# The reciprocal deviations of four window tiles: ScalarE's square root and VectorE's reciprocal in place of GpSimd's power

## The chip, the cores and the metric

The kernel runs on the eight cores of one Trainium2 chip, one program on all of them. Times are device microseconds of the slowest core. A core has TensorE (PE, matrix products), VectorE (DVE), ScalarE (ACT, functions by table), GpSimd (POOL) and queues of transfers (DMA) that SyncE (SP) issues here. The engines run beside each other and wait for one another by semaphores; each works off its own list of instructions strictly in order.

## The reference

The input is 32 images of 128 channels and 28 by 28 pixels. A block of two binarised 3x3 convolutions with batch normalisations (over all 32 images) and a residual comes first, then every image is a sequence of 784 tokens with 128 channels, and two sublayers follow, each on tokens normalised over the channels:

```python
x = _L0_conv_ref(x, w1, w2, gamma1, beta1, gamma2, beta2)
t = _to_tokens(x)
t = t + _L1_attn_ref(_ln_t(t), Wt, Wx, bh, Wa, ba)   # banded additive attention, tanh scores, softmax
t = t + _L1_ffn_ref(_ln_t(t), router_w, w1, b1, w2, b2)   # 8 experts, top 2, gelu

def _ln_t(v, eps=1e-05):
    m = jnp.mean(v, axis=-1, keepdims=True)
    s = jnp.var(v, axis=-1, keepdims=True)
    return (v - m) / jnp.sqrt(s + eps)
```

The change is about `1 / sqrt(s + eps)` of the first `_ln_t`, for the first half of the tokens.

## The kernel before

Each core computes the convolutions of all 32 images (every core needs the statistics of the batch) and then attention and experts for its own four images. The convolution part lasts to about 127 us. What follows is cut into steps with a name and two numbers; `ORDER` is one long list of steps, written out by hand, and every engine walks through the same list and issues its own part of each step (`staged`). So the place of a step in the list sets where its instructions stand in the queue of its engine, and engines meet at semaphores alone.

The tokens of the attention are worked in two halves (the first number, b = 0 or 1) for four images (the second number, j). For the first half:

- `turn_windows 0 j` (PE): four windows of 128 tokens of image j are turned and centred into a PSUM bank of its own. The bank of image 0 is used again by `turn_windows 1 0`, which therefore waits for the semaphore `s_xw`, that is, until `normalise 0 0` has read it.
- `square_windows 0 j` (ACT) squares the bank; `window_sum 0 j` and `window_var 0 j` (DVE) make mean square plus 1e-5, 128x4 numbers.
- `window_rstd 0 j` (POOL) raises that to the power -0.5; `normalise 0 j` (DVE) multiplies the bank with it.
- `spread_rstd 0 0` (PE, 32 small products, waits for the deviations of all four images) spreads the numbers over the units, `keep_rstd 0 0` (ACT) copies them out of PSUM, `scale_queries 0 0` and `scale_keys 0 0` (DVE) scale queries and keys with them, `put_queries 0 0` (ACT) copies queries back to PSUM.
- `add 0 p` (DVE, POOL for p = 2 and 5), `tanh 0 p` (ACT), `score 0 p` (PE), eight times, and then the softmax.
- `high_w1` (ACT) and `low_w1` (POOL) split the first expert weights; the split is first needed by `keep_warm 0 0`, a run of 20 products whose results nobody reads.

On PE the order is `turn_windows 0 0` to `0 3`, `queries 0 0`, `keys 0 0`, `turn_windows 1 0`, `spread_rstd 0 0`, `turn_windows 1 1` and so on. The functions that ScalarE uses are Copy, Square, Identity, Tanh, Exp and Gelu. In the program of before it has a table load at its start, and three more from about 180 us on, for Gelu, Exp and Gelu.

Of the kernel before, what the change touches and what calls it, by code (L numbers as in the profile page):

```python
# [103 lines left out]


ORDER = """
    batch_norm 0 0, scale_w1 0 0, scale_w2 0 0, window_rstd 0 0, batch_norm 0 1, batch_norm 0 2, batch_norm 0 3,
    batch_norm 1 0, batch_norm 1 1, batch_norm 1 2, turn_windows 0 0, turn_windows 0 1, turn_windows 0 2, clip 0
    0, clip 0 1, clip 0 2, clip 0 3, window_rstd 0 1, clip 1 0, clip 1 1, clip 1 2, window_sum 0 0, window_rstd
    0 2, window_rstd 0 3, window_var 0 0, clip 1 3, window_sum 0 1, window_var 0 1, turn_windows 0 3, window_sum  # L110
    0 2, window_sum 0 3, window_var 0 2, window_var 0 3, queries 0 0, keys 0 0, normalise 0 0, square_windows 0
    0, normalise 0 1, normalise 0 2, turn_windows 1 0, normalise 0 3, batch_norm 1 3, window_sum 1 0,
    scale_queries 0 0, scale_keys 0 0, add 0 0, square_windows 0 1, square_windows 0 2, square_windows 0 3,
    high_w1 0 0, low_w1 0 0, add 0 1, square_windows 1 0, add 0 2, add 0 3, add 0 4, keep_rstd 0 0, put_queries
    0 0, add 0 5, add 0 6, square_windows 1 1, add 0 7, window_sum 1 1, window_var 1 0, spread_rstd 0 0,
    square_windows 1 2, window_var 1 1, window_sum 1 2, window_sum 1 3, square_windows 1 3, turn_windows 1 1,
    window_var 1 2, window_var 1 3, turn_windows 1 2, window_rstd 1 0, normalise 1 0, normalise 1 1, tanh 0 0,
    tanh 0 1, normalise 1 2, turn_windows 1 3, band 0 0, keep_warm 0 0, tanh 0 2, tanh 0 3, score 0 0, score 0
    1, band 0 1, score 0 2, band_max 0 0, score 0 3, queries 1 0, band_max 0 1, tanh 0 4, tanh 0 5, tanh 0 6,
    tanh 0 7, score 0 4, score 0 5, score 0 6, subtract_max 0 0, score 0 7, keep_scores 0 0, band 0 2, exp 0 0,  # L120
    subtract_max 0 1, sum 0 0, band 0 3, exp 0 1, inverse 0 0, divide 0 0, scale_queries 1 0, scale_keys 1 0,
    turn_scores 0 0, sum 0 1, keys 1 0, window_rstd 1 1, keep_rstd 1 0, spread_rstd 1 0, window_rstd 1 2,
    window_rstd 1 3, put_queries 1 0, add 1 0, add 1 1, inverse 0 1, band_max 0 2, widen 0 0, band_max 0 3,
    high_w2 0 0, keep_probs 0 0, divide 0 1, turn_probs 0 0, normalise 1 3, add_values 0 0, tanh 1 0, tanh 1 1,
    tanh 1 2, add 1 2, keep_warm 0 1, weigh_values 0 0, score 1 0, add 1 3, widen 0 1, add 1 4, square_t1 0 0,
    score 1 1, t1_sum 0 0, tanh 1 3, tanh 1 4, turn_t1 0 0, t1_var 0 0, score 1 2, add 1 5, turn_probs 0 1,
    score 1 3, tanh 1 5, tanh 1 6, add 1 6, score 1 4, t1_rstd 0 0, t1_normalise 0 0, add 1 7, low_x2 0 0,
    residual 0 0, logit_sum 0 0, top 0 0, subtract_max 0 2, top_index 0 0, turn_x2 0 0, add_values 0 1, low_w2 0
    0, gap 0 0, score 1 5, score 1 6, logits 0 0, subtract_max 0 3, chosen 0 0, weigh_values 0 1, sum 0 2, score
    1 7, tilt 0 0, turn_t1 0 1, turn_weights 0 0, up 0 0, up 0 1, weights 0 0, sum 0 3, round_weights 0 0,  # L130
    rest_weights 0 0, t1_sum 0 1, inverse 0 2, divide 0 2, inverse 0 3, turn_scores 1 0, high_x2 0 0, t1_var 0
    1, band 1 0, keep_probs 0 1, up 0 2, t1_normalise 0 1, tanh 1 7, turn_x2 0 1, band_max 1 0, divide 0 3, exp
    0 2, subtract_max 1 0, gate 0 0, keep_scores 1 0, exp 0 3, low_x2 0 1, residual 0 1, turn_probs 0 2,
    copy_weights 0 0, up 0 3, up 0 4, logit_sum 0 1, top 0 1, logits 0 1, square_t1 0 1, top_index 0 1,
    weigh_values 0 2, router_halves 0 0, keep_weights 0 0, gap 0 1, gelu 0 0, gelu 0 1, chosen 0 1, gelu 0 2,
    high_x2 0 1, up 0 5, tilt 0 1, up 0 6, keep_probs 0 2, up 0 7, gelu 0 3, gate 0 1, down 0 0, gelu 0 4,
    add_values 0 2, gelu 0 5, weights 0 1, turn_t1 0 2, up 1 0, high_t1 0 2, copy_weights 0 1, weigh 0 0, low_t1
    0 2, gelu 0 6, round_weights 0 1, weigh 0 1, rest_weights 0 1, down 0 1, weigh 0 2, weigh 0 3, square_t1 0
    2, t1_sum 0 2, gelu 0 7, keep_weights 0 1, gelu 1 0, exp 1 0, high_x2 0 2, weigh 0 4, t1_var 0 2, weigh 0 5,
    turn_weights 0 1, t1_normalise 0 2, weigh 0 6, weigh 0 7, down 0 2, down 0 3, gelu 1 1, down 0 4, sum 1 0,  # L140
    low_x2 0 2, inverse 1 0, residual 0 2, down 0 5, logit_sum 0 2, keep_probs 0 3, finish 0 0, gelu 1 2, gelu 1
    3, up 1 1, top 0 2, turn_x2 0 2, turn_probs 0 3, divide 1 0, top_index 0 2, gate 0 2, high_t1 0 3, gap 0 2,
    gelu 1 4, gelu 1 5, down 0 6, down 0 7, add_values 0 3, chosen 0 2, logits 0 2, weigh 1 0, tilt 0 2, low_t1
    0 3, weights 0 2, weigh 1 1, up 1 2, up 1 3, square_t1 0 3, weigh_values 0 3, round_weights 0 2, weigh 1 2,
    rest_weights 0 2, copy_weights 0 2, weigh 1 3, t1_rstd 0 1, t1_sum 0 3, gelu 1 6, up 1 4, up 1 5, t1_var 0
    3, weigh 1 4, t1_normalise 0 3, weigh 1 5, low_x2 0 3, down 1 0, turn_t1 0 3, up 1 6, keep_weights 0 2, down
    1 1, gelu 1 7, residual 0 3, turn_weights 0 2, up 1 7, up 2 0, gelu 2 0, gelu 2 1, down 1 2, high_x2 0 3,
    down 1 3, weigh 1 6, logit_sum 0 3, up 2 1, top 0 3, turn_x2 0 3, gelu 2 2, add_values 1 0, up 2 2, widen 0
    2, widen 0 3, keep_probs 1 0, turn_probs 1 0, up 2 3, logits 0 3, top_index 0 3, gap 0 3, gelu 2 3,
    weigh_values 1 0, weigh 1 7, up 2 4, low_t1 1 0, high_t1 1 0, down 1 4, up 2 5, gelu 2 4, gate 0 3, down 1  # L150
    5, chosen 0 3, turn_t1 1 0, tilt 0 3, weigh 2 0, up 2 6, weigh 2 1, gelu 2 5, weights 0 3, t1_sum 1 0, down
    1 6, round_weights 0 3, square_t1 1 0, t1_var 1 0, down 1 7, copy_weights 0 3, rest_weights 0 3, gelu 2 6,
    turn_weights 0 3, finish 1 0, up 2 7, up 3 0, t1_normalise 1 0, turn_probs 1 1, weigh 2 2, weigh 2 3,
    turn_x2 1 0, down 2 0, low_product 2 1, low_x2 1 0, t1_rstd 0 2, high_product 2 1, down 2 1, residual 1 0,
    weigh 2 4, keep_weights 0 3, up 3 1, logit_sum 1 0, weigh 2 5, top 1 0, add_values 1 1, keep_probs 1 1,
# [1434 lines left out]
```

## Time and profile before

| | |
|---|---|
| time, median of 3 runs | 281.94 us (281.83 to 282.13) |
| profiled execution, its time | 283.85 us |
| profiled execution, span of the slowest core (core 5) | 282.1 us |
| spans of the eight cores | 276.4 to 282.1 us |
| PE, DVE, ACT, POOL busy (core 5) | 252.2, 243.6, 208.4, 56.1 us |
| idle of POOL before its four and four `window_rstd` (L705) | 7.5 us |
| idle of PE before its scores, for tanh (L1447) | 6.4 us |
| chain that ended last, by engine | PE 37%, DVE 27%, ACT 15%, issue 11%, DMA 8%, POOL 1% |

Rows give the line of the program, the engine, the operation, output and input tiles (`arena` is one large tile that most data lies in) and their shapes. An idle time in brackets is that of the engine before the row, with what ended it. Consecutive equal instructions stand in one row with a count (x2); their common length is then shorter than count times one, since an engine starts the next a little before the last has ended. L1156 is `window_sum`, L1159 `window_var`, L1153 `clip`, L1162 `normalise`, L705 `window_rstd`, L844 `square_windows`, L831 `high_w1`, L850 `keep_rstd`, L853 `put_queries`, L1170 `scale_queries`, L529 `add`, L1402 `turn_windows`, L1424 `keys`, L1436 `spread_rstd`, L1206 the softmax's reciprocal, L1287 the products with the token weights.

### The profile page before, as it was taken

To read this page: it belongs to the slowest core of one execution; us is meant where nothing else is said; L and a number is where in the kernel's file an instruction comes from. 1 tells how busy PE (TensorE), PEld (TensorE's weight loads), DVE (VectorE), ACT (ScalarE), POOL (GpSimd) and SP (SyncE) were. 2 spreads that over 40 slices of the span, in tenths; PEclk is the share of its full clock that TensorE was granted. 3 is DMA by queue.
4 is the path that set the end of the run, shared out by engine and by line. 5 is a ranking of instruction groups with operands and counts; after the bars stand their busy time and mean duration, and the time that the engine had idled before them with its cause. 6 is when DMAs were issued, how large, how long until landed. Compare 5 with 4: busy or idle time off the path is not lost.

```text
span 282.1 us, 5088 instructions; the slowest of 8 cores (276.4 to 282.1 us)
## 1 busy us (share of the span) xinstructions
PE 252.2 (89%) x1681; PEld 150.8 (53%) x1681; DVE 243.6 (86%) x610; ACT 208.4 (74%) x386; POOL 56.1 (20%) x76
## 2 busy tenths in 40 slices
PE   5799999997999999978876677799995999999995
PEld 2455555564666555646621433466663766666552
DVE  1489999998899999979899999898885789999784
ACT  1259999891589999998598589769754576867761
POOL 7000000005000000004855665321151030110000
PEclk9999999999999999999999999999998899999999
DMA  6999999300000000000000000062466527165360
GB/s 159 301 329 318 334 321 311 79 3 0 0 2 2 0 2 0 0 5 0 3 0 0 2 0 0 5 228 67 166 48 210 174 88 249 66 203 173 146 230 28
DMA packets 12202, 30.00 MB, mean 106 GB/s; under 512 B 2216, under 2 KB 6032, under 8 KB 12176
## 3 DMA queue, kind: packets, MB, share of 16 engines
q1 hardware_dynamic: 12176, 29.69, 33.8%
q8 instruction: 13, 0.21, 0.3%
q14 instruction: 13, 0.11, 0.2%
HBM read 27.98 MB, written 1.71 MB: 105 GB/s over the span
## 4 chain that ended last, share of the span: by engine, by line
PE 37%; DVE 27%; ACT 15%; issue 11%; DMA 8%; POOL 1%; SPq 0%; DVEq 0%; ACTq 0%; POOLq 0%
PE psX L1559 9%; ACT arena L857 6%; DMA arena<-in_x_dram 4%; DVE arena L969 3%; DMA arena<-token_weights 3%; ACT arena L755 3%; PE psW L1348 3%; DVE arena L1079 3%; PE psA L1348 2%; PE psF L1348 2%; DVE arena L1066 2%; DVE arena L1087 2%; DVE arena L959 2%; PE psA L1534 2%; DVE arena L960 2%
## 5 line engine op out<-in xcount | busy, mean ns | idle before, releaser
L755 ACT ACTIVATE arena<-arena 128x784 bf16<-128x784 f32 (+1 forms) x51 | 43.2, 847 | 0.3
L1287 DVE TENSOR_TENSOR arena<-arena 128x392 f32<-128x392 f32 x64 | 35.2, 578 | 3.2 <-DMA arena<-token_weights 2.7
L1559 PE MATMUL psX<-arena,w2f 128*128 128x392 f32 x92 | 36.5, 494 | 0.2 <-DVE arena L1287 0.2
L751 ACT ACTIVATE arena<-arena 128x784 f16<-128x784 f32 (+1 forms) x34 | 27.5, 810 | 0.4
L1348 PE MATMUL psA<-arena 128*128 128x392 f16 (+2 forms) x144 | 24.8, 325 | 2.5 <-DVE arena L969 2.0
L1348 PE MATMUL psW<-arena 128*128 128x392 f16 (+2 forms) x144 | 24.7, 325 | 1.5 <-DVE arena L969 1.5
L857 ACT ACTIVATE arena<-arena,bh 128x1568 f32<-128x1568 f32 x16 | 24.5, 1592 | 1.6 <-DVE arena L529 1.6
L1348 PE MATMUL psX<-arena 128*128 128x392 f16 (+2 forms) x144 | 24.7, 325 | 0.4 <-DVE arena L969 0.4
L1348 PE MATMUL psF<-arena 128*128 128x392 f16 (+2 forms) x144 | 24.7, 325 | 0.0
L671 POOL TENSOR_TENSOR bnv<-bnv,neg_half 128x1 f32<-128x1 f32 x2 | 1.2, 577 | 113.8 <-DVE bnv L1042 113.8
L927 ACT ACTIVATE arena<-psA,rwT 128x392 f32<-128x392 f32 x32 | 18.6, 580 | 5.1 <-PE psA L1536 5.1
L927 ACT ACTIVATE arena<-psX,rwT 128x392 f32<-128x392 f32 x32 | 18.7, 586 | 4.1 <-PE psX L1536 4.0
L726 POOL TENSOR_TENSOR arena<-arena,neg_half 98x4 f32<-98x4 f32 x8 | 8.6, 1079 | 64.5 <-DVE arena L1225 64.5
L1348 PEld LDWEIGHTS psA<-arena 128*128 128x128 f16 x144 | 13.7, 97 | 12.9 <-issue 1.8
L1348 PEld LDWEIGHTS psW<-arena 128*128 128x128 f16 x144 | 14.0, 98 | 11.2 <-DVE arena L969 1.9
L1447 PE MATMUL psF<-arena,wa 128*32 128x392 f32 x128 | 13.9, 504 | 6.4 <-ACT arena L857 6.4
L1348 PEld LDWEIGHTS psX<-arena 128*128 128x128 f16 x144 | 14.0, 98 | 10.0 <-DVE arena L969 0.8
L1559 PEld LDWEIGHTS psX<-arena,w2f 128*128 128x128 f32 x92 | 16.4, 190 | 5.1 <-DVE arena L1287 0.6
L1348 PEld LDWEIGHTS psF<-arena 128*128 128x128 f16 x144 | 13.8, 98 | 9.8 <-DVE arena L969 0.7
L969 DVE TENSOR_TENSOR arena<-arena 128x784 f16<-128x784 f16 x31 | 17.6, 568 | 0.6
L1079 DVE SCALAR_TENSOR_TENSOR arena<-arena 128x784 f32<-128x784 f32 x16 | 15.5, 970 | 1.0 <-ACT arena L745 0.9
L745 ACT ACTIVATE arena<-psA 128x784 f32<-128x784 f32 x8 | 6.6, 824 | 12.1 <-PE psA L1348 11.8
(228 smaller groups left out, 606.7 us busy)
## 6 DMA issues: line engine op xcount, KB each, us to landing
arena<-token_weights SPq DMA_DIRECT2D x16, 784.0 KB, 6.6
arena<-in_x_dram SPq DMA_DIRECT2D x15, 784.0 KB, 18.7
out_dram<-arena SPq DMA_DIRECT2D x7, 196.0 KB, 6.7
arena<-in_L_conv_w_dram SPq DMA_DIRECT2D x2, 576.0 KB, 11.5
w1f<-in_L_ffn_w_dram SPq DMA_DIRECT2D x1, 512.0 KB, 16.7
w2f<-in_L_ffn_w_dram SPq DMA_DIRECT2D x1, 512.0 KB, 17.2
arena<-in_x_dram SPq DMA_DIRECT2D x1, 420.0 KB, 7.0
arena<-in_x_dram SPq DMA_DIRECT2D x1, 364.0 KB, 8.8
```

Of the source, the lines that this page charges most:

```text
L726: g_.tensor_tensor(rstd2[:, n % 2, :], lvar2[:, n % 2, :], neg_half[0:TOK, 0:LT], ALU.pow).then_inc(s_rstd2, 1)
L745: a_.activation(halves_of(rounded[:, g % 2, :])[:, h0:h1], conv_ps[g % SLOTS_A][:, h0:h1, 0:HALF], ACT.Copy, scale=1.0 / HIGH, bias=ROUND_ ...
L751: a_.activation(halves_of(conv1[:, 2 * g + 1, :])[:, h0:h1], halves_of(rounded[:, g % 2, :])[:, h0:h1], ACT.Copy, bias=-ROUND_EVEN, accum_ ...
L755: return a_.activation(squares, v, ACT.Square, accum_out=sums[:, 1, n:n + 1])
L857: a_.activation(v, v, ACT.Tanh, bias=bh4[:, 0:1]).then_inc(s_tanh, 1)
L927: a_.activation(hidden[:, v % HIDDEN_RING, :], up[v % 2][:, 0:HALF], ACT.Gelu, bias=rwT[:, 1, j:j + 1], scale=1.0 / W_SCALE).then_inc(s_ge ...
L969: v_.tensor_tensor(pads[:, n % PAD_RING, :], bits[:, g % 2, 0:T], bits[:, g % 2, T:], ALU.add).then_inc(s_padok, 1)
L1079: v_.scalar_tensor_tensor(xres[:, n, :], rounded[:, g % 2, :], ROUND_EVEN, xres[:, n, :], ALU.subtract, ALU.add, accum_out=sums[:, 0, at:a ...
L1287: v_.tensor_tensor(weighed[:, v % WEIGHED_RING, :], hidden[:, v % HIDDEN_RING, :], spread[:, b % SPREAD_RING, j * HALF:(j + 1) * HALF], AL ...
L1348: ins = mm(rows_of(dst[:, b, 0:HALF])[:, r0 - b * ROWS:r1 - b * ROWS, c0:c1], cw[:, c, k * P:(k + 1) * P], signs[:, r0 + down:r1 + down, c ...
L1447: ins = mm(psF[COLS * c:COLS * (c + 1), 0, 0:HALF], w_, h[:, (BLOCKS * b + j) % RING, at_:at_ + HALF], start=(j == 0), stop=(j == BLOCKS - 1))
L1559: mm(acc[:, 0:HALF], w2f[:, j, :], weighed[:, v % WEIGHED_RING, :], start=False, stop=(j == EXPERTS - 1)).then_inc(s_down, 1)
```

## The change

The four steps `window_rstd 0 j` leave the list. In their place `window_std 0 j` takes the square root on ScalarE and `window_inverse 0 j` its reciprocal on VectorE. The four `window_rstd 1 j` stay on GpSimd. ScalarE's Sqrt stands in another table than Tanh, so the program also calls Sqrt once on one column at its start, and Tanh once on one column in a new step `load_tanh 0 0`, behind the four roots.

```diff
+        table = sb("table", [P, 1])
+        s_std = sem("window_std_ready")
+        s_table = sem("table_scratch_written")
...
+            act.wait_ge(s_zeros, 1)
+            a_.activation(table[:, :], squares[:, 0:1], ACT.Sqrt).then_inc(s_table, 1)
             keep_weights(0, psW)
...
+                if name == "window_std":
+                    act.wait_ge(s_var[j], 1)
+                    a_.activation(rstd[:, j, :], lvar[j], ACT.Sqrt).then_inc(s_std, 1)
+                if name == "load_tanh":
+                    act.wait_ge(s_table, 1)
+                    a_.activation(table[:, :], table[:, :], ACT.Tanh)
...
+                if name == "window_inverse":
+                    dve.wait_ge(s_std, j + 1)
+                    v_.reciprocal(rstd[:, j, :], rstd[:, j, :]).then_inc(s_rstd[j], 1)
```

In `ORDER` the part from the first `window_sum` now reads (the rest of the list keeps its order):

```diff
     window_sum 0 0, window_var 0 0, window_sum 0 1,
+    window_inverse 0 0,
     clip 1 3, window_var 0 1, turn_windows 0 3, window_sum 0 2, window_sum 0 3,
+    window_inverse 0 1,
     window_var 0 2, window_var 0 3,
+    window_inverse 0 2, window_inverse 0 3,
     queries 0 0, keys 0 0, normalise 0 0,
...
     square_windows 0 1, square_windows 0 2, square_windows 0 3,
+    window_std 0 0, window_std 0 1, window_std 0 2, window_std 0 3, load_tanh 0 0,
     high_w1 0 0,
```

Before, VectorE had this from its first window sum to the first two normalisations (TENSOR_REDUCE is `window_sum`, the TENSOR_SCALAR of 128x4 `window_var`, of 128x368 `clip 1 3`, TENSOR_TENSOR `normalise`):

```order
L1156 TENSOR_REDUCE arena<-arena 128x4
L1159 TENSOR_SCALAR arena<-arena 128x4
L1153 TENSOR_SCALAR arena<-arena 128x368
L1156 TENSOR_REDUCE arena<-arena 128x4
L1159 TENSOR_SCALAR arena<-arena 128x4
L1156 TENSOR_REDUCE arena<-arena 128x4 x2
L1159 TENSOR_SCALAR arena<-arena 128x4 x2
L1162 TENSOR_TENSOR arena<-psA,arena 128x512 x2
```

With the change it has this, from the same place (the lines are numbered anew):

```order
L1168 TENSOR_REDUCE arena<-arena 128x4
L1171 TENSOR_SCALAR arena<-arena 128x4
L1168 TENSOR_REDUCE arena<-arena 128x4
L1174 RECIPROCAL arena<-arena 128x4
L1165 TENSOR_SCALAR arena<-arena 128x368
L1171 TENSOR_SCALAR arena<-arena 128x4
L1168 TENSOR_REDUCE arena<-arena 128x4 x2
L1174 RECIPROCAL arena<-arena 128x4
L1171 TENSOR_SCALAR arena<-arena 128x4 x2
L1174 RECIPROCAL arena<-arena 128x4 x2
L1177 TENSOR_TENSOR arena<-psA,arena 128x512 x2
```

Four reciprocals stand between, the first of them ahead of the clip and of the second `window_var`, the last two between the variances and the first `normalise`.

ScalarE had this from the last two `square_windows` of the first half on (then `high_w1`, `square_windows 1 0`, `keep_rstd`, `put_queries`):

```order
L844 ACTIVATE arena<-psW 128x512 x2
L831 ACTIVATE w1hl<-w1f 128x1024
L844 ACTIVATE arena<-psA 128x512
L850 ACTIVATE arena<-psX 128x408
L853 ACTIVATE psF<-arena 128x472
```

It now has the four roots, a table load and the call of Tanh between them and `high_w1`:

```order
L850 ACTIVATE arena<-psW 128x512 x2
L853 ACTIVATE arena<-arena 128x4 x4
L856 ACT_TABLE_LOAD
L856 ACTIVATE table<-table 128x1
L837 ACTIVATE w1hl<-w1f 128x1024
L850 ACTIVATE arena<-psA 128x512
L862 ACTIVATE arena<-psX 128x408
L865 ACTIVATE psF<-arena 128x472
```

TensorE's list is the same in both programs; from `queries 0 0` on it reads (line numbers of the changed program; the last rows are `turn_windows 1 0`, `spread_rstd 0 0` in two rows, and `turn_windows 1 1`):

```order
L1430 MATMUL psF<-arena,wqkc 32x392 x4
L1439 MATMUL psF<-arena,wqkc 32x408 x4
L1417 MATMUL psA<-centre,arena 128x128 x4
L1451 MATMUL psX<-ident,arena 32x96 x12
L1451 MATMUL psX<-ident,arena 32x120 x4
L1417 MATMUL psX<-centre,arena 128x128 x4
```

## Rows read from the trace of the kernel before

**Rows 1.** Spans and granted clock of three of the eight cores.

```profile
core 0: 279.9 us, clock 1.000
...
core 5: 282.1 us, clock 0.994
core 6: 279.3 us, clock 0.994
```

**Rows 2.** Core 5, all waits, 200 us to the end.

```profile
DVE arena L1287 <- DMA arena<-token_weights: 2.7, 1, 2.7
```

**Rows 3.** Chain that ended last, core 5, 133 to 146 us: start, length, what.

```profile
134.60 1.99 POOL arena L705 x2
...
136.73 0.94 PE psX L1436 x32
...
137.69 0.52 ACT arena L850
...
138.31 0.58 DVE arena L1170
```

**Rows 4.** TensorE in order of time, 129 to 141 us.

```profile
135.39 1.13 PE L1402 MATMUL psA<-centre,arena 128*128 128x128 f32 x8 [0.95 <-DVE arena L1162]
```

**Rows 5.** VectorE in order of time, 132 to 136.5 us.

```profile
132.11 0.35 DVE L1153 TENSOR_SCALAR arena<-arena 128x368 f32<-128x368 f32 x1
132.38 0.69 DVE L1156 TENSOR_REDUCE arena<-arena 128x4 f32<-128x512 f32 x1
133.10 0.17 DVE L1159 TENSOR_SCALAR arena<-arena 128x4 f32<-128x4 f32 x1
133.18 1.27 DVE L1156 TENSOR_REDUCE arena<-arena 128x4 f32<-128x512 f32 x2
...
134.56 1.28 DVE L1162 TENSOR_TENSOR arena<-psA,arena 128x512 f32<-128x512 f32 x2
```

**Rows 6.** ScalarE in order of time: start, length, instruction, idle before.

```profile
133.00 0.60 ACT L844 ACTIVATE arena<-psW 128x512 f32<-128x512 f32 x1 [0.18 <-PE psW L1402]
133.50 1.05 ACT L831 ACTIVATE w1hl<-w1f 128x1024 f16<-128x1024 f32 x1
```

**Rows 7.** ScalarE, 178 to 188 us: table load and a small activation.

```profile
179.85 0.47 ACT L910 ACTIVATE arena<-psW 24x392 f16<-24x392 f32 x1
180.33 1.28 ACT L927 ACT_TABLE_LOAD   x1
181.63 0.59 ACT L927 ACTIVATE arena<-psA,rwT 128x392 f32<-128x392 f32 x1
...
186.59 0.21 ACT L895 ACTIVATE arena<-arena 98x8 f32<-98x8 f32 x1 [1.72 <-DVE arena L1251]
```

**Rows 8.** VectorE's reciprocals: count, ns, times.

```profile
L1206 DVE RECIPROCAL arena<-arena x5: 167/168/243, 157.9 to 195.8; 112x4 f32<-112x4 f32 x4, 112x16 f32<-112x16 f32 x1
```

**Rows 9.** Core 5, TensorE after an idle of 2.27 us.

```profile
159.84 0.60 PE L1469 MATMUL psW<-ident,arena 112*128 112x112 f32 x4 [2.27 <-POOL arena L717]
...
162.28 1.03 PE L1481 MATMUL psA<-arena 128*128 128x104 f32 x8
```

**Rows 10.** Core 1, TensorE after the same idle.

```profile
158.11 0.60 PE L1469 MATMUL psW<-ident,arena 112*128 112x112 f32 x4 [2.27 <-POOL arena L717]
...
161.63 1.60 PE L1481 MATMUL psA<-arena 128*128 128x104 f32 x8
```

**Rows 11.** Core 1, two stretches: length, busy by engine, granted clock.

```profile
158.10:159.40 1.30, 1.29 (x10) 0.95 (x11) 1.30 (x1) 1.19 (x2) 1.30 (x1) 1.00 0.00 0
159.40:162.80 3.40, 3.40 (x14) 2.35 (x13) 3.40 (x7) 2.46 (x2) 1.81 (x2) 0.50 0.00 0
```

**Rows 12.** Core 4, TensorE after the same idle.

```profile
158.68 1.01 PE L1469 MATMUL psW<-ident,arena 112*128 112x112 f32 x4 [2.27 <-POOL arena L717]
```

**Rows 13.** Core 4, the stretch behind it.

```profile
158.70:162.00 3.30, 3.30 (x12) 1.96 (x13) 3.30 (x2) 2.63 (x3) 2.93 (x1) 0.50 0.00 0
```

**Rows 14.** Core 0, VectorE's waits, 240 us to the end: total, times, longest.

```profile
DVE arena L1287 <- DMA arena<-token_weights: 2.3, 1, 2.3
```

More of the change, by code:

```diff
@@ L106 @@
 ORDER = """
[L107 to L155, printed above, removed]
+    batch_norm 0 0, scale_w1 0 0, scale_w2 0 0, batch_norm 0 1, batch_norm 0 2, batch_norm 0 3, batch_norm 1 0,
@@ new lines @@
+    batch_norm 1 1, batch_norm 1 2, turn_windows 0 0, turn_windows 0 1, turn_windows 0 2, clip 0 0, clip 0 1,
+    clip 0 2, clip 0 3, clip 1 0, clip 1 1, clip 1 2, window_sum 0 0, window_var 0 0, window_sum 0 1,
+    window_inverse 0 0, clip 1 3, window_var 0 1, turn_windows 0 3, window_sum 0 2, window_sum 0 3,
+    window_inverse 0 1, window_var 0 2, window_var 0 3, window_inverse 0 2, window_inverse 0 3, queries 0 0,
+    keys 0 0, normalise 0 0, square_windows 0 0, normalise 0 1, normalise 0 2, turn_windows 1 0, normalise 0 3,
@@ new lines @@
+    batch_norm 1 3, window_sum 1 0, scale_queries 0 0, scale_keys 0 0, add 0 0, square_windows 0 1,
+    square_windows 0 2, square_windows 0 3, window_std 0 0, window_std 0 1, window_std 0 2, window_std 0 3,
+    load_tanh 0 0, high_w1 0 0, low_w1 0 0, add 0 1, square_windows 1 0, add 0 2, add 0 3, add 0 4, keep_rstd 0
+    0, put_queries 0 0, add 0 5, add 0 6, square_windows 1 1, add 0 7, window_sum 1 1, window_var 1 0,
+    spread_rstd 0 0, square_windows 1 2, window_var 1 1, window_sum 1 2, window_sum 1 3, square_windows 1 3,
@@ new lines @@
+    turn_windows 1 1, window_var 1 2, window_var 1 3, turn_windows 1 2, window_rstd 1 0, normalise 1 0,
+    normalise 1 1, tanh 0 0, tanh 0 1, normalise 1 2, turn_windows 1 3, band 0 0, keep_warm 0 0, tanh 0 2, tanh
+    0 3, score 0 0, score 0 1, band 0 1, score 0 2, band_max 0 0, score 0 3, queries 1 0, band_max 0 1, tanh 0
+    4, tanh 0 5, tanh 0 6, tanh 0 7, score 0 4, score 0 5, score 0 6, subtract_max 0 0, score 0 7, keep_scores 0
+    0, band 0 2, exp 0 0, subtract_max 0 1, sum 0 0, band 0 3, exp 0 1, inverse 0 0, divide 0 0, scale_queries 1
@@ new lines @@
+    0, scale_keys 1 0, turn_scores 0 0, sum 0 1, keys 1 0, window_rstd 1 1, keep_rstd 1 0, spread_rstd 1 0,
+    window_rstd 1 2, window_rstd 1 3, put_queries 1 0, add 1 0, add 1 1, inverse 0 1, band_max 0 2, widen 0 0,
+    band_max 0 3, high_w2 0 0, keep_probs 0 0, divide 0 1, turn_probs 0 0, normalise 1 3, add_values 0 0, tanh 1
+    0, tanh 1 1, tanh 1 2, add 1 2, keep_warm 0 1, weigh_values 0 0, score 1 0, add 1 3, widen 0 1, add 1 4,
+    square_t1 0 0, score 1 1, t1_sum 0 0, tanh 1 3, tanh 1 4, turn_t1 0 0, t1_var 0 0, score 1 2, add 1 5,
@@ new lines @@
+    turn_probs 0 1, score 1 3, tanh 1 5, tanh 1 6, add 1 6, score 1 4, t1_rstd 0 0, t1_normalise 0 0, add 1 7,
+    low_x2 0 0, residual 0 0, logit_sum 0 0, top 0 0, subtract_max 0 2, top_index 0 0, turn_x2 0 0, add_values 0
+    1, low_w2 0 0, gap 0 0, score 1 5, score 1 6, logits 0 0, subtract_max 0 3, chosen 0 0, weigh_values 0 1,
+    sum 0 2, score 1 7, tilt 0 0, turn_t1 0 1, turn_weights 0 0, up 0 0, up 0 1, weights 0 0, sum 0 3,
+    round_weights 0 0, rest_weights 0 0, t1_sum 0 1, inverse 0 2, divide 0 2, inverse 0 3, turn_scores 1 0,
@@ new lines @@
+    high_x2 0 0, t1_var 0 1, band 1 0, keep_probs 0 1, up 0 2, t1_normalise 0 1, tanh 1 7, turn_x2 0 1, band_max
+    1 0, divide 0 3, exp 0 2, subtract_max 1 0, gate 0 0, keep_scores 1 0, exp 0 3, low_x2 0 1, residual 0 1,
+    turn_probs 0 2, copy_weights 0 0, up 0 3, up 0 4, logit_sum 0 1, top 0 1, logits 0 1, square_t1 0 1,
+    top_index 0 1, weigh_values 0 2, router_halves 0 0, keep_weights 0 0, gap 0 1, gelu 0 0, gelu 0 1, chosen 0
+    1, gelu 0 2, high_x2 0 1, up 0 5, tilt 0 1, up 0 6, keep_probs 0 2, up 0 7, gelu 0 3, gate 0 1, down 0 0,
@@ new lines @@
+    gelu 0 4, add_values 0 2, gelu 0 5, weights 0 1, turn_t1 0 2, up 1 0, high_t1 0 2, copy_weights 0 1, weigh 0
+    0, low_t1 0 2, gelu 0 6, round_weights 0 1, weigh 0 1, rest_weights 0 1, down 0 1, weigh 0 2, weigh 0 3,
+    square_t1 0 2, t1_sum 0 2, gelu 0 7, keep_weights 0 1, gelu 1 0, exp 1 0, high_x2 0 2, weigh 0 4, t1_var 0
+    2, weigh 0 5, turn_weights 0 1, t1_normalise 0 2, weigh 0 6, weigh 0 7, down 0 2, down 0 3, gelu 1 1, down 0
+    4, sum 1 0, low_x2 0 2, inverse 1 0, residual 0 2, down 0 5, logit_sum 0 2, keep_probs 0 3, finish 0 0, gelu
@@ new lines @@
+    1 2, gelu 1 3, up 1 1, top 0 2, turn_x2 0 2, turn_probs 0 3, divide 1 0, top_index 0 2, gate 0 2, high_t1 0
+    3, gap 0 2, gelu 1 4, gelu 1 5, down 0 6, down 0 7, add_values 0 3, chosen 0 2, logits 0 2, weigh 1 0, tilt
+    0 2, low_t1 0 3, weights 0 2, weigh 1 1, up 1 2, up 1 3, square_t1 0 3, weigh_values 0 3, round_weights 0 2,
+    weigh 1 2, rest_weights 0 2, copy_weights 0 2, weigh 1 3, t1_rstd 0 1, t1_sum 0 3, gelu 1 6, up 1 4, up 1 5,
+    t1_var 0 3, weigh 1 4, t1_normalise 0 3, weigh 1 5, low_x2 0 3, down 1 0, turn_t1 0 3, up 1 6, keep_weights
@@ new lines @@
+    0 2, down 1 1, gelu 1 7, residual 0 3, turn_weights 0 2, up 1 7, up 2 0, gelu 2 0, gelu 2 1, down 1 2,
+    high_x2 0 3, down 1 3, weigh 1 6, logit_sum 0 3, up 2 1, top 0 3, turn_x2 0 3, gelu 2 2, add_values 1 0, up
+    2 2, widen 0 2, widen 0 3, keep_probs 1 0, turn_probs 1 0, up 2 3, logits 0 3, top_index 0 3, gap 0 3, gelu
+    2 3, weigh_values 1 0, weigh 1 7, up 2 4, low_t1 1 0, high_t1 1 0, down 1 4, up 2 5, gelu 2 4, gate 0 3,
+    down 1 5, chosen 0 3, turn_t1 1 0, tilt 0 3, weigh 2 0, up 2 6, weigh 2 1, gelu 2 5, weights 0 3, t1_sum 1
@@ L156 @@
+    0, down 1 6, round_weights 0 3, square_t1 1 0, t1_var 1 0, down 1 7, copy_weights 0 3, rest_weights 0 3,
+    gelu 2 6, turn_weights 0 3, finish 1 0, up 2 7, up 3 0, t1_normalise 1 0, turn_probs 1 1, weigh 2 2, weigh 2
+    3, turn_x2 1 0, down 2 0, low_product 2 1, low_x2 1 0, t1_rstd 0 2, high_product 2 1, down 2 1, residual 1
+    0, weigh 2 4, keep_weights 0 3, up 3 1, logit_sum 1 0, weigh 2 5, top 1 0, add_values 1 1, keep_probs 1 1,
     top_index 1 0, gap 1 0, logits 1 0, weigh_values 1 1, weigh 2 6, up 3 2, down 2 2, up 3 3, high_x2 1 0, down
```

## The prediction

> **What bounds the kernel now.** I read the spans of the cores first. Cores 0, 3, 5 and 6 set the time: the first and last of the three besides core 5 end at 279.9 and 279.3 us, core 5 at 282.1 [rows 1]; the other four are 2 to 3 us shorter (the table gives 276.4 as the shortest). Core 5 owes its last 2.2 us to one wait of 2.7 us for token weights [rows 2]. The profiled execution took 283.85 us, 1.7 more than its span; 279.9 + 1.7 = 281.6 is close to the median of 281.94, so an execution without core 5's long wait is what the median shows. I therefore work out a shift of the work common to all cores in core 5's times, and add it to 281.94.
>
> Then the chain that ended last. Between 133 and 139 us it passes exactly through the part that is changed: two powers on GpSimd end at 136.59, TensorE spreads them from 136.73, ScalarE copies from 137.69, VectorE scales the queries from 138.31 [rows 3]. All tanh work, the softmax and the experts hang on that, so what is won or lost before 138.31 moves everything behind it. But two neighbours are hardly late: TensorE had finished `turn_windows 1 0`, which stands ahead of the spreading, only at 135.39 + 1.13 = 136.52, and that had waited for the first `normalise` [rows 4]. VectorE has no pause at all from 132.38 to the third `normalise` [rows 5]. GpSimd's four powers ran beside this for nothing.
>
> **VectorE, with the change.** Until the second `window_sum` ends at 132.38 + 0.69 = 133.07 nothing differs [rows 5]. Then it must take the reciprocal of image 0. That needs the root, and ScalarE's roots stand behind the last `square_windows`, which runs from 133.00 to 133.60 because TensorE delivers so late [rows 6]. An activation of 98x8 takes 0.21 us and the next starts about 0.1 before its end [rows 7]; a 128x4 root is nearest to it, so the first runs from 133.50 to 133.71. VectorE stands idle from 133.07 to 133.74. Queued behind are the clip, the second variance, and both remaining sums. A reciprocal of 112x4 takes 0.17 us [rows 8], and each instruction of VectorE begins some 0.08 before the last ends (two sums in 1.27, two normalisations in 1.28, against 0.69 for one [rows 5]). Going on with those lengths: reciprocal to 133.91, clip (0.35) to 134.17, variance (0.17) to 134.26, two sums to 135.45, reciprocal to 135.54, two variances to 135.71. The third root can start only when its variance is there: it takes 135.66 to 135.87, the fourth to 135.98; the reciprocals end at 136.07 and 136.18. So all four deviations are ready 0.4 us before the 136.59 of before, but the first `normalise` starts at 136.10 in place of 134.56 and ends at 136.78: 1.54 late, made about of 0.68 idle, four reciprocals at 0.09, the two hops to ScalarE and back, and the clip that used to fill a hole.
>
> **TensorE.** `turn_windows 1 0` needs the bank that this `normalise` reads. Before, it started 0.15 after the latter's end (134.56 + 0.68 = 135.24, then 135.39) [rows 4, 5]; now at 136.92. It takes 1.13, the next can be issued about 0.14 before its end, so the spreading starts at 137.91, not 136.73, and takes 0.94 with its end [rows 3]: done at 138.83 to 138.85. That alone is 1.2 us late.
>
> **ScalarE.** Behind the fourth root, from 135.98: table load 1.28, Tanh on one column to 137.5, `high_w1` (1.05 [rows 6]) to 138.45, `square_windows 1 0` (0.60) to 138.95, then `keep_rstd`. By its own queue it can start at 138.85, by TensorE at 138.88. VectorE's next sum needs that square: 138.98 to 139.66, and `scale_queries` follows at 139.58, not 138.31. Three queues come out within 0.1 us; the sum is **+1.27 us**. None of ScalarE's added 2 us hides anything on the far side; before, it was idle there. The load by the row: it begins at the end of the last activation, 180.32, lasts 1.28, and the next begins at 181.63 [rows 7]; against an activation that overlaps, 1.4 us. The Trainium skill ("ScalarE: Activation LUTs", section "What ACT_TABLE_LOAD costs") has about 1283 ns for the load and 1380 ns more for a drain, 2.66 us in all. The row agrees with the first number and shows no such drain beside it. By the page ScalarE would be the last, 1.38 later, and the whole would be an estimate of 281.94 + 1.27 + 1.38 = 284.6; by the row it is 283.2.
>
> **Edits that cost nothing.** Sqrt on one column at the start runs while ScalarE waits for the first transposed weights; without that cover it would be one small activation, 0.2. GpSimd loses four powers. Its `low_w1` comes 2 us later, behind `high_w1`, and ends by 140.7, when its `add` gets its keys; that add feeds only the third tanh, some 3 us on. `keep_warm` waits for `low_w1`, but TensorE reaches it only after three more turns behind the spreading. Nothing behind 139.6 changes its order.
>
> **TensorE's clock.** TensorE idled 0.95 us before `turn_windows 1 0` [rows 4]; it now idles from 134.44 to 136.92, 2.48 us. Before, there is one idle of nearly this length, 2.27 us. After it core 5 goes on at full speed: eight L1481 in 1.03 us [rows 9]. Core 1 had the same idle and took 1.60 for them [rows 10], since its granted clock stood at 0.50 (1.2 GHz) from 159.40 to 162.80, after 1.00 in the 1.3 us since it had resumed [rows 11]. In core 4 it stood at 0.50 at once, from 158.70 [rows 12, 13]. So such an idle lowers the clock in some cores and not in others; the new one is a little longer. Here the critical work is right behind it: the turn and the spreading, 1.9 us. A fall at once makes them about twice as long save for the passage of the last product, at most +1.65; a fall 1.3 us later, as in core 1, leaves 0.35. I take the middle, **+1.0**. Nothing, the low bound, stays in the range. One of four cores with nearly the same end is enough for it to be seen in the time, so I hold it likelier than not. Later lateness of TensorE is mostly covered, since tanh on ScalarE paces that stretch.
>
> **Sum.** 281.94 + 1.27 + 1.0 = 284.2 us. In terms of the profiled execution, 283.85 + 2.3 = 286.1 if core 5's long wait came again, and 284.2 if not.
>
> **Rivals.**
> - The delay alone, no clock fall in a slowest core: 281.94 + 1.27 = 283.2 (282.9 to 283.5, as the three queues' latencies may be a few tenths off). For it: core 5 went through the 2.27 us idle at 1.00. Chance 0.26.
> - The table switch costs twice its row, 2.6 us: ScalarE is then the last of the three queues, at 281.94 + 1.27 + 1.3 = 284.5. Against it: [rows 7]. It would cover most of the clock's price, so the two hardly add up. Chance 0.05. The Trainium skill's drain, above, would be this case.
> - Not slower: the transfers of token weights meet differently. VectorE of core 0 waits 2.3 us for one late in the kernel [rows 14]; if the shift of 1.3 to 2.3 us changes which cores transfer together, that wait can vanish: 281.94 + 2.3 - 2.3 = 281.9, and 280.9 with the delay alone. It decides once all of cores 0, 3 and 6 lose more than 1.7 us. Against it: the same list of steps shifts in all cores by nearly the same time, so they meet as before. Chance 0.10, about even within 0.2% or faster.
> - The change does what its parts suggest, since the powers were in the chain: deviations 0.4 us earlier, 281.5. That needs `turn_windows 1 0` not to stand ahead of the spreading, but it does, and it needs the first `normalise` done. Chance 0.03.
>
> **How the numbers follow.** The forecast (delay and clock, 283.5 to 284.9 by the price of 0.35 to 1.65) has 0.51; 0.05 is left for slower than 285. The range of 282.9 to 285.0 takes in the first rival and the second, and leaves out some 2 in 10. Within 0.2% (0.56 us, about what a measurement of this kernel can tell from no change) or faster come the last two rivals and a little: faster 0.07, same 0.08, slower 0.85.
>
> **What would show it.** In the profile after: VectorE idle about 0.7 us before the first reciprocal, for ScalarE; roots of 0.2 and reciprocals of 0.17 us; deviations ready near 136.2; the first `normalise` near 136.1; TensorE idle 2.5 us before `turn_windows 1 0`; `scale_queries` at 139.6 or, with the clock at 0.50 there, up to 141.2; the stretch from there to the end as long as before. I am wrong if `scale_queries` starts before 139, if ScalarE's load holds it past 139 with TensorE waiting, or if the end does not move with it.

## The result, and the profile after

The changed kernel takes 283.87 us (median of six executions) against 281.88 for the kernel before beside it; the ratio is 1.0068, 95% interval 1.004 to 1.0096, so 1.1 to 2.7 us slower. One of the six had a die at a lower clock and is left out of the ratio. The profiled execution took 283.96, with a span of 282.2 in its slowest core, core 7.

The spans of the two cores of that execution from which the rows below come:

```profile
core 3: 277.6 us, clock 1.000
...
core 7: 282.2 us, clock 0.994
```

The chain that ended last, core 7 (start, length, what), answers to [rows 3]. GpSimd has gone from it; in its place stand four reciprocals, the first `normalise` (L1177), `turn_windows 1 0` (L1417) and then the spreading (L1451), which are both much longer than before:

```profile
133.25 0.18 DVE arena L1174
...
135.34 0.27 DVE arena L1174 x2
135.61 0.59 DVE arena L1177
...
136.33 2.05 PE psA L1417 x8
138.38 1.52 PE psX L1451 x32
...
139.93 0.52 ACT arena L862
...
140.54 0.58 DVE arena L1185
```

ScalarE of core 7, in order of time, answers to [rows 6]: the last square (L850), the four roots (L853), the load and Tanh on one column (L856), `high_w1` (L837), `square_windows 1 0`:

```profile
132.52 0.60 ACT L850 ACTIVATE arena<-psW 128x512 f32<-128x512 f32 x1 [0.17 <-PE psW L1417]
133.02 0.20 ACT L853 ACTIVATE arena<-arena 128x4 f32<-128x4 f32 x1
133.78 0.21 ACT L853 ACTIVATE arena<-arena 128x4 f32<-128x4 f32 x1 [0.56 <-DVE arena L1171]
135.10 0.30 ACT L853 ACTIVATE arena<-arena 128x4 f32<-128x4 f32 x2 [1.11 <-DVE arena L1171]
135.42 1.28 ACT L856 ACT_TABLE_LOAD   x1
136.71 0.20 ACT L856 ACTIVATE table<-table 128x1 f32<-128x1 f32 x1
136.82 1.04 ACT L837 ACTIVATE w1hl<-w1f 128x1024 f16<-128x1024 f32 x1
138.42 0.60 ACT L850 ACTIVATE arena<-psA 128x512 f32<-128x512 f32 x1 [0.55 <-PE psA L1417]
```

VectorE of core 7 answers to [rows 5]. The first row is the variance of the second batch norm; with its end at 125.87 the rows of several cores can be compared, since up to here nothing differs from core to core but the start. L1168 are the sums, L1174 the reciprocals, L1171 the variances, L1165 the clip, L1177 `normalise`, L1185 `scale_queries`:

```profile
125.72 0.15 DVE L1054 TENSOR_SCALAR bnv<-bna 128x1 f32<-128x1 f32 x1
...
131.91 0.69 DVE L1168 TENSOR_REDUCE arena<-arena 128x4 f32<-128x512 f32 x1 [0.17 <-ACT arena L850]
133.25 0.18 DVE L1174 RECIPROCAL arena<-arena 128x4 f32<-128x4 f32 x1 [0.65 <-ACT arena L853]
133.34 0.32 DVE L1165 TENSOR_SCALAR arena<-arena 128x368 f32<-128x368 f32 x1
133.58 0.16 DVE L1171 TENSOR_SCALAR arena<-arena 128x4 f32<-128x4 f32 x1
133.65 1.27 DVE L1168 TENSOR_REDUCE arena<-arena 128x4 f32<-128x512 f32 x2
134.84 0.17 DVE L1174 RECIPROCAL arena<-arena 128x4 f32<-128x4 f32 x1
134.92 0.21 DVE L1171 TENSOR_SCALAR arena<-arena 128x4 f32<-128x4 f32 x2
135.34 0.27 DVE L1174 RECIPROCAL arena<-arena 128x4 f32<-128x4 f32 x2 [0.20 <-ACT arena L853]
135.53 1.26 DVE L1177 TENSOR_TENSOR arena<-psA,arena 128x512 f32<-128x512 f32 x2
...
140.54 0.57 DVE L1185 TENSOR_TENSOR arena<-psF,arena 128x392 f32<-128x392 f32 x1 [0.81 <-ACT arena L862]
```

The reader sees the stall of 0.65 us before the first reciprocal, behind it everything that waited in the queue, the third root that could start only at 135.10, and the first `normalise` at 135.53, that is 9.65 us behind the variance (in core 7 as in the other seven). Before it was 8.21 in all cores, so it is 1.44 late. In core 7 `scale_queries` starts 14.67 us behind the variance; before it was 11.95.

TensorE of core 3 answers to [rows 4]: an idle of 2.36 us, and then the two steps at full speed.

```profile
135.40 1.13 PE L1417 MATMUL psA<-centre,arena 128*128 128x128 f32 x8 [2.36 <-DVE arena L1177]
136.46 0.91 PE L1451 MATMUL psX<-ident,arena 128*32 128x96 f32 x32
```

Two stretches of core 7 and one of core 3, with busy times by engine and then the granted clock: in core 7 TensorE did nothing from 134.00 to 136.20, and ran at 0.51 of its clock in the 3.4 us behind; in core 3, with the same idle, it ran at 1.00.

```profile
134.00:136.20 2.20, 0.00 (x0) 0.00 (x0) 2.00 (x9) 1.08 (x3) 0.00 (x0) 1.00 0.00 0
136.20:139.60 3.40, 3.27 (x40) 2.95 (x40) 2.33 (x4) 2.25 (x4) 1.66 (x1) 0.51 0.00 0
```

```profile
136.20:139.60 3.40, 3.40 (x55) 3.09 (x55) 2.79 (x6) 2.67 (x5) 2.56 (x2) 1.00 0.00 0
```

Of the eight cores of this execution four (0, 1, 3, 5) keep the full clock and scale their queries 13.10 us behind the variance, 1.15 later than before; the other four (2, 4, 6, 7) fall to 0.50 (1.2 GHz) there and scale them at 14.54, 14.17, 14.56 and 14.67, so 2.2 to 2.7 later.

### The profile page after: what moved, and what is told of

It reads as the page before. It is cut to its first block, busy times and chain, and to the rows that moved or that the text cites. A ratio compares the mean times of both kernels' runs of the same rounds, so it can differ in the third digit from the quotient of the medians.

```text
span 282.2 us, 5095 instructions; the slowest of 8 cores (277.3 to 282.2 us)
## 1 busy us (share of the span) xinstructions
PE 253.5 (90%) x1681; PEld 151.6 (54%) x1681; DVE 243.9 (86%) x614; ACT 211.2 (75%) x393; POOL 52.1 (18%) x72
## 4 chain that ended last, share of the span: by engine, by line
PE 41%; DVE 26%; ACT 13%; issue 11%; DMA 6%; SPq 0%; POOL 0%; DVEq 0%; ACTq 0%; POOLq 0%
PE psX L1574 10%; ACT arena L869 6%; DMA arena<-in_x_dram 4%; DVE arena L981 3%; ACT arena L759 3%; PE psW L1363 3%; DVE arena L1091 3%; PE psA L1363 2%; DMA arena<-token_weights 2%; PE psF L1363 2%; DVE arena L1078 2%; DVE arena L1099 2%; PE psA L1496 2%; DVE arena L971 2%; DVE arena L972 2%
## 5 line engine op out<-in xcount | busy, mean ns | idle before, releaser
L869 ACT ACTIVATE arena<-arena,bh 128x1568 f32<-128x1568 f32 x16 | 24.6, 1594 | 1.6 <-DVE arena L533 1.6
```

The costliest lines, as they stand in the source:

```text
L869: a_.activation(v, v, ACT.Tanh, bias=bh4[:, 0:1]).then_inc(s_tanh, 1)
```

## The experiments

Kernels that were measured together ran on one chip, beside the kernel before; chips differ (the kernel before has medians from 281.7 to 283.1 us), so between chips only ratios are compared. "Stretch" is the start of the first `add` behind the second batch norm's variance, in the profiled execution, less that of before (13.22 us); "shortest core" is the mean over a kernel's executions of the shortest of the eight spans, less the same of the kernel before on that chip. The ratio is that of the times, and so of the slowest core.

| kernel | stretch, us | shortest core, us | ratio of times (95% interval) |
|---|---|---|---|
| the change, again | +1.15 (four cores), +1.6 to +2.7 (four) | +1.4 | 1.0078 (1.0048 to 1.0109) |
| its idle filled | +1.14 | +1.0 | 1.0009 (0.9983 to 1.0035) |
| its idle half filled | +1.14 | +1.2 | 0.9997 (0.9969 to 1.0024) |
| tables alone | 0.00 | -0.1 | 0.9992 (0.9961 to 1.0023) |
| spreading first | +0.35 | +0.3 | 0.9996 (0.9969 to 1.0023) |
| reciprocals last | +0.30 | +0.3 | 0.9993 (0.9965 to 1.0021) |
| interleaved anew | -0.86 | -0.7 | 0.9956 (0.9931 to 0.9981) |
| powers, interleaved anew | -0.14 (seven cores), +0.45 (one) | +0.3 | 1.0008 (0.998 to 1.0035) |
| before, two sums more | +1.12 | +1.1 | 1.0029 (1.0004 to 1.0054) |
| before, four sums more | +2.56 | +2.4 | 1.007 (1.0043 to 1.0098) |
| before, six sums more | +4.0 | +4.3 | 1.0165 (1.0117 to 1.0213) |

**The idle filled.** In the changed kernel:

```diff
+FILL = 34
...
                 if name == "turn_windows":
...
+                    if b and j == 0:
+                        for _ in range(FILL):
+                            mm(psX[:, 0, 0:P], ident16[:, :], ident16[:, :], start=True, stop=True)
                     if b and j != 1:
                         pe.wait_ge(s_xw, j + 1)
```

> The changed kernel with 34 small products (128 columns, result unread) on TensorE in its idle ahead of turn_windows 1 0. If the clock fall behind that idle is the second half of the loss, no core shows a granted clock of 0.50 between the first normalise and scale_queries, scale_queries starts 13.1 us behind the second batch norm's variance in every core (before 11.95; the change 13.1 in four cores and 14.2 to 14.7 in four), and the time is 1.15 us above before. Rival: the fall is not due to the idle (or costs nothing in the end): 2 us above before, as with the change.

The queries are scaled at 13.10 in all eight cores and none shows 0.50 there, as the first theory has it. The time came out lower than it said: 1.0009, and the expected 1.0041 lies outside the interval. So the clock fall is due to the idle, but the 1.15 us of the delay hardly showed in the slowest core, though the shortest core is 1.0 us longer.

**The idle half filled, and the change again** on the same chip.

> The changed kernel with 17 in place of 34 small unread products at the head of the same idle, so that about 1.4 us of it are left. If the length of the idle decides, no core shows 0.50 there, the scaling of the queries starts 13.1 us behind the variance in every core, and the time is 1.15 us above before (ratio 1.004) and 0.6 to 1 us below the changed kernel on this chip. Rival: the delay of 1.15 us without the fall is taken up later, and the ratio to before stays below 1.003, as the lower half of the interval of the filled kernel has it; or the half filled idle still lowers the clock in some cores.

> The changed kernel once more, on the same chip as the next one. Some three to five of the eight cores show a granted clock of 0.50 right behind TensorE's idle of 2.4 us, one of them or a neighbour in time is the slowest, and the time is 1.7 to 2.3 us above before.

TensorE of the half filled kernel's slowest core, core 7 (17 small products, 1.21 us idle, turn, spreading), and the stretch from there, with the clock at 1.00:

```profile
135.85 1.12 PE L1415 MATMUL psX<-ident 128*128 128x128 f16 x17
138.19 1.16 PE L1421 MATMUL psA<-centre,arena 128*128 128x128 f32 x8 [1.21 <-DVE arena L1178]
139.28 0.91 PE L1455 MATMUL psX<-ident,arena 128*32 128x96 f32 x32
```

```profile
138.10:141.40 3.30, 3.21 (x51) 2.91 (x52) 2.90 (x6) 2.65 (x5) 1.51 (x1) 1.00 0.00 0
```

No core fell, each scaled at 13.1, and the time was that of before (0.9997), against 1.0078 for the change itself. In the change four cores of eight fell again (0, 3, 4, 6), scaling at 14.24, 14.03, 13.54 and 14.61. The two intervals do not meet: without the fall the change is not measurably slower, with it it is. The two ratios lie 0.8% apart, 2.3 us, and no fall cost that much (1.57 at most), so the size of this difference is partly scatter; the intervals allow for 0.7 us. The first rival held too: the delay alone is mostly not seen in the slowest core, though it is in the shortest (+1.2).

The time of scaling does not show the whole price of a late fall. In core 4 of the change again the clock fell 1.35 us after TensorE had resumed. Its queries were scaled only 0.44 behind those of the unfallen cores, but the next turn of the second half took 2.08 us in place of 1.16. The squares that need these turns stand ahead of the first tanh (L869) in ScalarE's queue, so this tanh started 17.42 us behind the variance. In core 5, which did not fall, it was 16.30. ScalarE of core 4 (its variance ended at 126.44), then of core 5 (at 125.40), each with the last square of the second half and the first tanh:

```profile
143.36 0.60 ACT L850 ACTIVATE arena<-psW 128x512 f32<-128x512 f32 x1 [0.30 <-PE psW L1417]
143.86 3.08 ACT L869 ACTIVATE arena<-arena,bh 128x1568 f32<-128x1568 f32 x2
```

```profile
140.08 1.25 ACT L850 ACTIVATE arena<-psW 128x512 f32<-128x512 f32 x2
141.70 1.60 ACT L869 ACTIVATE arena<-arena,bh 128x1568 f32<-128x1568 f32 x1 [0.37 <-DVE arena L533]
```

At the first tanh the eight fallen cores of both profiles are 1.07 to 1.57 us behind the unfallen ones, 1.3 in the mean.

**Tables alone.** The kernel before, with its powers, plus:

```diff
+            act.wait_ge(s_zeros, 1)
+            a_.activation(table[:, :], squares[:, 0:1], ACT.Sqrt).then_inc(s_table, 1)
             keep_weights(0, psW)
...
+                if name == "load_tanh":
+                    act.wait_ge(s_table, 1)
+                    a_.activation(table[:, :], table[:, :], ACT.Tanh)
```

> The kernel before, with the powers on GpSimd, plus the change's two table switches alone: Sqrt on one column at the start, and behind the last square_windows of the first half the table load and Tanh on one column. If ScalarE's part is covered by its idle of 2.0 us there, square_windows 1 0 starts as before (136.6 in core 5's times) and the time is within 0.2 us of before. Rival: the switch costs more than its row (2.7 us in all): square_windows 1 0 and keep_rstd come 0.5 to 1 us late and so does the end.

ScalarE of core 7: load, Tanh on one column, `high_w1`, and then still 0.50 us idle for TensorE before `square_windows 1 0`. The load took 1.28 us, and the next instruction began 0.01 behind it.

```profile
132.51 1.28 ACT L851 ACT_TABLE_LOAD   x1
133.80 0.20 ACT L851 ACTIVATE table<-table 128x1 f32<-128x1 f32 x1
133.91 1.04 ACT L835 ACTIVATE w1hl<-w1f 128x1024 f16<-128x1024 f32 x1
135.45 0.60 ACT L848 ACTIVATE arena<-psA 128x512 f32<-128x512 f32 x1 [0.50 <-PE psA L1409]
```

Nothing moved in the stretch. ScalarE's new work is covered where the rest is in time.

**Reciprocals last.** The change with the list altered: `window_inverse 0 0` and `0 1` behind `window_var 0 3`.

> The changed kernel with all four reciprocals behind the last window_var on VectorE; nothing else moved. If the stall at the first reciprocal (0.65 us idle, and the third root that can start only behind it) is the cause of the late normalise, the first normalise starts 0.4 to 0.5 us later than before in place of 1.4, TensorE's idle ahead of turn_windows 1 0 shrinks from 2.4 to 1.4 us so that no clock falls there, and the time is 0.1 to 0.4 us above before. Rival: the hand-over to ScalarE and back and the four reciprocals as such cost the 1.2 us wherever they stand: 1 us above before.

VectorE of core 1: two variances, four reciprocals in a row, two normalisations, without a pause:

```profile
134.96 0.28 DVE L1171 TENSOR_SCALAR arena<-arena 128x4 f32<-128x4 f32 x2
135.16 0.54 DVE L1174 RECIPROCAL arena<-arena 128x4 f32<-128x4 f32 x4
135.61 1.26 DVE L1177 TENSOR_TENSOR arena<-psA,arena 128x512 f32<-128x512 f32 x2
```

The first `normalise` is 0.59 late (0.4 to 0.5 expected), not 1.44, though it has the same roots and reciprocals. The other 0.85 us are the stall and its consequences. TensorE's idle is 1.51 us, and no clock fell there. The rival falls.

**Spreading first.** The change with `spread_rstd 0 0` ahead of `turn_windows 1 0`, `keep_rstd` ahead of `high_w1`, `window_sum 1 0` behind `scale_keys`.

> The changed kernel with spread_rstd ahead of turn_windows 1 0 on TensorE, keep_rstd ahead of high_w1 on ScalarE and window_sum 1 0 behind scale_keys on VectorE. If the late first normalise hurts only because turn_windows 1 0 stands ahead of the spreading, the spreading starts at the last reciprocal, 10 us behind the variance in place of 11.5, and the first add is 0.4 us later than before (held by square_windows 1 0 and its sum): 0.4 us above before, with at most a small price of the clock. Rival: the deviations themselves are late, or the order of the list does not matter: 1.2 to 2 us above before.

TensorE of core 2: the spreading waits for the last reciprocal only, and the turn stands behind it. The stretch loses 0.35 in place of 1.15, although `normalise` is as late as with the change (9.65). No clock fell there.

```profile
135.65 0.91 PE L1451 MATMUL psX<-ident,arena 128*32 128x96 f32 x32 [1.80 <-DVE arena L1174]
136.49 1.16 PE L1417 MATMUL psA<-centre,arena 128*128 128x128 f32 x8
```

**Interleaved anew.** The change's steps, in this order (and 15 in place of 20 products in `keep_warm 0 0`):

```diff
...
+    window_std 0 0, square_windows 0 2, clip 1 3, window_sum 0 1, window_var 0 1, window_inverse 0 0,
+    turn_windows 0 3, square_windows 0 3, window_std 0 1, window_sum 0 2, window_inverse 0 1,
+    window_var 0 2, window_std 0 2, window_sum 0 3, window_inverse 0 2, window_var 0 3,
+    window_std 0 3, load_tanh 0 0, queries 0 0, keys 0 0, normalise 0 0, window_inverse 0 3,
+    spread_rstd 0 0, normalise 0 1, normalise 0 2, keep_rstd 0 0, turn_windows 1 0, normalise 0 3,
+    scale_queries 0 0, scale_keys 0 0, high_w1 0 0, low_w1 0 0, put_queries 0 0, add 0 0, ...
```

> The changed kernel with its steps interleaved anew: each root directly behind the square that runs while its variance is made, each reciprocal one sum later, the third variance ahead of the fourth sum, the first normalise ahead of the last reciprocal, spread_rstd ahead of turn_windows 1 0, keep_rstd ahead of high_w1, window_sum 1 0 behind the first adds, and 15 in place of 20 unread products. If the roots on ScalarE are a gain once no queue waits for another's late part, the deviations are ready about 0.9 us earlier than before, the first add starts 0.7 us earlier than before (12.5 us behind the variance, not 13.2) and the time is 0.7 us below before, 2.7 below the change. Rival: VectorE, not the deviations, bounds this stretch, and the first add comes no earlier than 13.2: no gain over before.

VectorE of core 0: reciprocals between the sums, with no stall for ScalarE, the first `normalise` ahead of the last reciprocal, and `scale_queries` right behind the last normalisation. Below it stands TensorE's idle, now 1.29 us:

```profile
133.97 0.17 DVE L1174 RECIPROCAL arena<-arena 128x4 f32<-128x4 f32 x1
...
134.62 0.17 DVE L1174 RECIPROCAL arena<-arena 128x4 f32<-128x4 f32 x1
...
135.42 0.17 DVE L1174 RECIPROCAL arena<-arena 128x4 f32<-128x4 f32 x1
...
135.61 0.68 DVE L1177 TENSOR_TENSOR arena<-psA,arena 128x512 f32<-128x512 f32 x1
136.21 0.17 DVE L1174 RECIPROCAL arena<-arena 128x4 f32<-128x4 f32 x1
...
138.10 0.57 DVE L1185 TENSOR_TENSOR arena<-psF,arena 128x392 f32<-128x392 f32 x1
```

```profile
136.53 0.91 PE L1451 MATMUL psX<-ident,arena 128*32 128x96 f32 x32 [1.29 <-DVE arena L1174]
```

This kernel beats both: 0.9956 of before, and 0.86 us earlier at the first add (0.56 at the first tanh). The rival, no gain over before, falls. The fewer unread products stand behind the first add and have no part in the 0.86; the time contains them.

**Powers, interleaved anew.** The kernel before in that same order.

> The kernel before in that same new order, its four powers still on GpSimd, each behind its variance. If the engines matter and not only the order, the powers of 1 us each end about 0.2 us earlier than before at best, and the first add starts at 13.0 to 13.3: at most 0.2 us below before. Rival: the order alone is the gain, and this kernel is as fast as the interleaved change (first add at 12.5).

The first add comes only 0.14 earlier, and the first tanh 0.15 later. The idle before the spreading was 2.02 us. In cores 1 and 3 the clock fell behind it; in core 1 it fell at once, and spreading and turn took 1.49 and 2.08. Core 3 fell 0.7 us later and lost in the turns alone, so that its first add shows nothing; at the first tanh both cores are 1.6 us behind the other six. The rows of core 1:

```profile
136.92 1.49 PE L1436 MATMUL psX<-ident,arena 128*32 128x96 f32 x32 [2.02 <-POOL arena L705]
138.34 2.08 PE L1402 MATMUL psA<-centre,arena 128*128 128x128 f32 x8
```

So the order alone gains next to nothing even where the clock held, and it leaves an idle long enough for some cores to fall; the 0.86 takes the shorter chain of deviations as well.

**Before, made late.** The kernel before with repeated window sums into a tile of their own ahead of the first `normalise`, and TensorE's idle filled with 24, 50 or 78 small products:

```diff
                 if name == "normalise":
+                    if n == 0:
+                        for _ in range(REPEATS):
+                            link(v_.tensor_reduce(lag[:, :], sq[3], AX_X, ALU.add))
                     dve.wait_ge(s_rstd[j], b + 1)
```

Six repeats:

> The kernel before with six repeated window sums (0.72 us each, into an unused tile) ahead of the first normalise on VectorE, and 78 small unread products in TensorE's longer idle so that its clock holds. The turn of the second half then comes 4.3 us later and the spreading, which had waited 0.3 us for the last power, 3.9 to 4.0 us later. If lateness of this stretch goes to the end whole, the time is 3.9 us above before (ratio 1.014). Rival: later work takes up a part of any lateness here, and the time rises by less than 3 us.

Two and four:

> The kernel before, powers on GpSimd, with two repeated window sums ahead of the first normalise and 24 small unread products in TensorE's idle. Every core scales its queries 1.1 us later than before, as in the changed kernel without a clock fall, but with none of its roots, tables or reciprocals. If a lateness of that size goes into the span of every core but shows little in the slowest one, the fastest core is 1.1 us longer and the time less than 0.6 us (ratio below 1.002), as with the two filled kernels. Rival: the filled kernels owe their good times to something else of the change, and here the time rises by the whole 1.1 us (1.004).

> The same with four repeated sums and 50 products: 2.5 us late in every core. Six repeats gave 4.0 us in the stretch and 4.7 (3.3 to 6.0) in the time. If lateness goes through whole, 2.5 us above before (1.009) and the fastest core longer by as much; if the slowest core takes up about 1 us of it, 1.5 us above before.

Lateness of 1.12, 2.56 and 4.0 us lengthens the shortest core by 1.1, 2.4 and 4.3. The time rises by 0.0029, 0.007 and 0.0165 of 283, or 0.8, 2.0 and 4.7 us, each within about 0.7 to 1.4. With six sums the rival of less than 3 us falls. With two and four the time lies between what the two theories gave, and each interval holds the whole lateness as well as a partial one, so these runs do not decide.

The evidence that a delay is lost in the slowest core is therefore that of the two filled kernels: their intervals end at 1.0035 and 1.0024, below the 1.0041 of the whole delay. The three kernels with a delay near 1.15 us have a mean ratio of 1.0012, or 0.3 us. Whether the roots and tables of the filled kernels have a part in it is not shown, since the third kernel, which has neither, allows the whole delay.

## Why the prediction was right

- **The forecast**, 284.2 us (282.9 to 285.0) against 283.87, and 2.3 us slower against 2.0: direction, range and size held.
- **VectorE's stall** was there as worked out: 0.65 us idle (0.67 expected), reciprocals of 0.17 to 0.18, the third root held back by a variance queued behind the first reciprocal. The first `normalise` was 1.44 late, 1.54 expected. The four deviations were ready 0.5 us earlier than before (0.4 expected), which did not help, as worked out.
- **TensorE's order** turned that into the delay: `turn_windows 1 0` started 0.13 behind the `normalise`, the spreading 1.06 behind that where the clock held. The delay of 1.27 measured 1.15. Both halves of the cause of this delay are shown, since taking away either one (reciprocals last, spreading first) leaves 0.3 us of it.
- **ScalarE's switch** cost its row, 1.28 us and 0.01 to 0.02 behind it, and was covered (tables alone: stretch unchanged). The rival of twice that falls.
- **The clock.** In the two profiled executions of the change 8 of 16 cores fell behind the idle of 2.36 us. The price was 0.44 to 1.57 us at the scaled queries, 1.20 in the mean, where I had taken 1.0 between 0.35 and 1.65. That the fall makes the change measurably slower the filled kernels show; that was stronger than I had it.
- **A step that missed:** "Later lateness of TensorE is mostly covered, since tanh on ScalarE paces that stretch." It is not covered. The turns of the second half feed squares that stand ahead of the first tanh, and core 4 of the change again lost 0.44 at the queries (the 0.35 of the sum) but 1.12 at that tanh. With the price taken there, the least was 1.07 and the mean 1.3, so the low bound of 0.35 and the middle of 1.0 were too low for a core that falls.
- **Where the sum was off:** it added the delay whole, "a shift of the work common to all cores", and the clock's price whole. For the shortest core a shift goes through: from scaled queries to the end the shortest cores take 139.5 to 139.9 us in every profile. In the slowest core the filled kernels show 0.3 and -0.1 us in place of 1.15. Without the fall I would have said 283.2, and the mean of the three kernels says about 282.3.
- **Luck:** that the total still came out near is partly two errors that oppose each other, the delay too large and the price too small. At the first tanh a core that falls is 2.2 to 2.7 us late; less some 0.8, this leaves 1.4 to 1.9 beside the 2.0 measured (1.1 to 2.7). This is an argument, and no run isolates it.
- **Open:** what takes up a part of the delay in the slowest core. In the profiled execution of before, four cores waited 1.5 to 2.7 us for token weights (two of them in [rows 2] and [rows 14]), in those of the two filled kernels none over 1.3. My third rival named a vanishing of these waits. But in tables alone, where nothing moved, none is over 0.9 either, so single profiles cannot tell. The start of the stretch (124.6 to 128.7 us over all profiles) differs by execution too and helps to decide which core is slowest: core 5 of before, whose last 2.2 us I put down to its wait alone, had started 0.6 us later than core 0.

## What to carry to other kernels

Before a function moves to an engine that looks idle, walk down the in-order queues of both: a hand-over there and back stalls whatever stands behind the waiting instruction, and what it delays may in turn stand ahead of the step that is critical. Here the same roots and reciprocals made the kernel 0.7% slower or 0.4% faster by the order of the list (and five unread products fewer). An idle of TensorE of some 2 us ahead of critical products cost the cores whose clock fell 1.1 to 1.6 us behind it; 17 or 34 unread products in it delayed nothing here. Read the price of a fall where the later work of TensorE is needed too, and not only at the first step behind it.
